# A fourth buffer of stacked attention operands, new orders of work on every engine, and a last expert in two halves

## The chip, the cores and the metric

The kernel runs on all 8 cores of one Trainium2 chip. The cores don't talk to each other: each has 8 of the 64 sequences of the batch. The metric is the time on the device of one execution, in microseconds, which the slowest core sets. TensorE is called PE, VectorE DVE, ScalarE ACT, GpSimd POOL and SyncE (which here only issues DMAs) SP.

## The reference

One decoder layer over x (64 sequences of 128 positions of 128 features): causal self-attention with 16 heads of 8 features, rotary angles and a bias that grows with distance; cross-attention to 120 keys; and a mixture of 16 experts, 4 of which count for each token, with 2 shared ones. The loop over all experts is dense: each is computed for each token.

```python
x = x + attn(layernorm(x))        # q, k = rope(x @ wq.T), rope(x @ wk.T)
                                  # softmax(q @ k.T / sqrt(8) + slope * (j - i), causal) @ v @ wo.T + bo
x = x + xattn(layernorm(x), ctx)  # softmax(x @ ctx.T / sqrt(128), masked) @ ctx @ W.T + b
n = layernorm(x)
h = einsum('td,edf->etf', n, gate_w); u = einsum('td,edf->etf', n, up_w)
y = einsum('etf,efd->etd', silu(h) * u, down_w)
x = x + einsum('etd,te->td', y, combine) + shared(n)   # combine: top 4 of 16 by group
```

## The kernel before

A core's 8 sequences are handled as 4 quarters of 2 sequences (`QUARTERS`), 8 batches of 1, and 2 chunks of 4 (512 tokens). Each engine follows a list of steps written out by hand (`TENSOR_ORDER`, `VECTOR_ORDER`, `SCALAR_ORDER`, `POOL_ORDER`); a step such as `S.24` is a letter code with a number, the same code stands in several engines' lists, and semaphores tie them together. An engine does its steps strictly in its own order. These are the codes that matter here:

- `A0`, `N1`: statistics and normalisation of a quarter of x (DVE L609 to L620, with a power on POOL, L398 and L400). `A1` transposes it, `AQ`, `AK`, `AV` make queries, keys and values; DVE rotates queries and keys (L652 to L658). `A3`, `B3`, `A4`, `B4` split each into three bf16 parts (`split`).
- SP copies the parts, six DMAs per quarter (L352), into one of three buffers of stacked operands, `stacks`. These have 120 rows: 64 causal rows that never change, 8 rows for each of six pairs of parts, and 8 of constant bias. The causal rows are filled once per buffer, by four copies from `mask_sb`, steps `FL.0` to `FL.11`: two on ACT (L492) and two on DVE (L333) for each buffer. Quarter 3 uses the buffer of quarter 0 again, so `stack(3)` in the DMA queue waits until the eight `T` of quarter 0 are done (`t_ps`).
- Attention of batch b runs in four units of four heads: `S` are scores on PE into bank `pS` (L873), of which DVE takes the row maxima (L672); `M` turns a batch's maxima into rows of the operands (POOL L447 copies, PE transposes, ACT writes `high` at L521, DVE writes `nm`); `T` are the scores transposed, less the maxima (L901, L902, bank `pT`), of which ACT takes exp (L532); `V` multiplies by the values (L916); `U` moves the sums out.
- `C1` to `C7` are, batch by batch, the rest of self-attention and all of cross-attention, with `N2` and `N3` the two normalisations between; `XB`, `XW`, `MK` are additions and masks on POOL for them. `FL`, `XB` and `MK` wait for little and can stand nearly anywhere.
- `L3` transposes a chunk's normalised tokens, `R` gives the router's logits, `K0` to `K3` is the choice of experts on DVE. `W` splits the weights of gate and up into a high part (ACT) and a low part `gate_l`, `up_l` (POOL L454), 18 steps on POOL, all ahead of the first expert.
- `E.i` is the first half of expert i (0 to 17 for chunk 0, 18 to 35 for chunk 1): three matmuls for gate and three for up of 512 columns each (L986 to L988), tanh on ACT (L572), two operations on DVE (L776, L782) that give `gb`. `F.i` is its second half: four sequences times `w_d` on PE (L999), four scaled copies on ACT (L588), two additions on POOL (L479) into `x2`. The last one, `F.35`, is added by DVE straight from PSUM in two halves (L791); an output DMA follows each. Experts 18 and on take turns between two sets of banks, since those of attention are free by then.
- `KW.n` are n matmuls on constants that nobody reads (L803). They stand where PE would be idle.

Of the kernel before, what the change touches and what calls it, by code (L numbers as in the profile page):

```python
# [65 lines left out]
BUFFERS = 3  # L66
# [5 lines left out]
def steps(table):  # L72
# [17 lines left out]
    A0.0 N1.0 A0.1 FL.2 FL.3 N1.1 AQ.0 AK.0 FL.6 A3.0 A0.2 A0.3 AQ.1 A4.0 N1.2 AK.1 N1.3 FL.7 FL.10 FL.11 A3.1 AK.2 AQ.2 S.0 S.1 A4.1 S.2 S.3 A3.2 S.4  # L90
# [1000 lines left out]
```

## Time and profile before

| | us |
|---|---|
| median of 3 runs (lowest, highest) | 183.38 (182.98, 183.66) |
| the profiled execution | 183.29 |
| its longest span, core 2 | 181.4 |
| spans of the other cores | 178.7 to 180.3 |
| PE busy on core 2 | 165.7 (91%) |
| DVE busy | 132.1 (73%) |
| ACT busy | 117.5 (65%) |
| POOL busy | 106.9 (59%) |

The span runs from the first to the last instruction of a core; the profiled execution's own time is 1.9 us above it. PE's busy time includes the warming matmuls, and matmuls overlap, so a busy PE is not one at its peak. Since the kernel passes through stages with different limits, the shares of the whole say little; the stretches have to be read one by one.

### The profile page before, as it was taken

How to read it: one execution, taken by the hardware profiler on the slowest of the kernel's cores; microseconds unless marked ns; L12 is line 12 of the kernel's file. 1: busy time of each engine (PE TensorE's matmuls, PEld its weight loads, DVE VectorE, ACT ScalarE, POOL GpSimd, SP SyncE). 2: the span in 40 equal slices, each digit the busy share in tenths (PEclk: the TensorE clock that was granted, in tenths of full speed). 3: DMA queues.
4: the chain of work that ended last, by engine and by line, in shares of the span. 5: the costliest groups of instructions: out<-in, count | busy, mean ns of one | idle time of the engine just before them, and what ended most of it. 6: DMA issues, size and time to landing. Idle time of an engine off the chain costs nothing.

```text
span 181.4 us, 4054 instructions; the slowest of 8 cores (178.7 to 181.4 us)
## 1 busy us (share of the span) xinstructions
PE 165.7 (91%) x1362; PEld 135.3 (75%) x1362; DVE 132.1 (73%) x351; ACT 117.5 (65%) x302; POOL 106.9 (59%) x185
## 2 busy tenths in 40 slices
PE   7987989999998798899999999999995999999972
PEld 6766867577676676578888888786985888888862
DVE  0789977898988768997846478669699846565651
ACT  2747884788764746446779766685662586685770
POOL 4426570477777949005895485977445256745763
PEclk9999999999999789999999999999999699999999
DMA  4843635736745300000000000000001000000001
GB/s 121 190 141 93 158 96 150 243 82 141 218 112 147 144 7 0 2 4 0 2 5 0 0 4 2 0 0 2 4 0 58 2 0 4 0 0 2 4 0 58
DMA packets 10748, 9.95 MB, mean 55 GB/s; under 512 B 1808, under 2 KB 10320, under 8 KB 10320
## 3 DMA queue, kind: packets, MB, share of 16 engines
q1 hardware_dynamic: 10032, 9.20, 18.6%
q10 hardware_dynamic: 696, 0.49, 0.9%
q8 instruction: 11, 0.18, 0.4%
q14 instruction: 9, 0.07, 0.1%
HBM read 5.99 MB, written 0.52 MB: 36 GB/s over the span
## 4 chain that ended last, share of the span: by engine, by line
PE 35%; issue 27%; POOL 16%; DVE 14%; ACT 3%; DMA 2%; POOLq 1%; DVEq 0%; ACTq 0%
POOL xw L479 8%; PE pY L999 5%; PE pS L873 4%; PE pV L916 4%; PE pX L796 4%; PE pT L902 3%; POOL rstd L400 3%; POOL up_l L454 3%; DVE xn L620 2%; DMA xl<-x_dram 2%; PE pT L901 2%; DVE stats L609 2%; DVE mx L672 2%; POOL mv L398 2%; PE pH L986 2%
## 5 line engine op out<-in xcount | busy, mean ns | idle before, releaser
L479 POOL TENSOR_TENSOR xw<-qr,xw 128x256 f32<-128x256 f32 x36 | 25.7, 732 | 20.5 <-ACT qr L590 10.7
L479 POOL TENSOR_TENSOR xw<-kr,xw 128x256 f32<-128x256 f32 x34 | 24.3, 733 | 13.9 <-ACT kr L588 13.4
L776 DVE SCALAR_TENSOR_TENSOR th<-th,pH 128x512 f32<-128x512 f32 x27 | 18.4, 683 | 15.2 <-ACT th L572 14.8
L999 PEld LDWEIGHTS pY<-w_d,xn1T 128*128 128x128 f32 x216 | 27.4, 191 | 2.0 <-issue 0.6
L999 PE MATMUL pY<-w_d,xn1T 128*128 128x128 f32 x216 | 28.8, 276 | 0.0
L672 DVE TENSOR_REDUCE mx<-pS 128x4 f32<-128x512 f32 x32 | 21.9, 684 | 5.7 <-PE pS L873 5.4
L532 ACT ACTIVATE PT<-pT 128x512 f32<-128x512 f32 x32 | 19.1, 596 | 10.7 <-PE pT L902 8.4
L588 ACT ACTIVATE qr<-pY,comb 128x128 f32<-128x128 f32 x64 | 18.2, 370 | 5.9 <-PE pY L999 3.6
L572 ACT ACTIVATE th<-pH 128x512 f32<-128x512 f32 x27 | 16.4, 606 | 6.6 <-PE pH L988 6.2
L782 DVE SCALAR_TENSOR_TENSOR xn1T<-th,pU 128x512 f32<-128x512 f32 x27 | 18.5, 687 | 1.5 <-PE pY L999 0.6
L902 PE MATMUL pT<-stacks 120*128 120x128 bf16 x128 | 15.6, 225 | 0.0
L400 POOL TENSOR_TENSOR rstd<-mv,mhalf 128x1 f32<-128x1 f32 (+1 forms) x20 | 12.2, 611 | 4.8 <-DVE mv L615 3.2
L873 PE MATMUL pS<-stacks 120*128 120x128 bf16 x128 | 13.1, 226 | 1.9 <-DVE mx L672 1.7
L398 POOL TENSOR_SCALAR mv<-mv 128x1 f32<-128x1 f32 (+1 forms) x19 | 5.2, 276 | 14.8 <-DVE mv L612 14.8
L803 PE MATMUL pV<-ones_r 128*128 128x256 f32 (+1 forms) x53 | 12.8, 387 | 1.0 <-POOL mone L390 1.0
L986 PE MATMUL pH<-x3h,gate_l 128*128 128x512 f32 x27 | 12.9, 477 | 0.7 <-POOL up_l L454 0.5
L873 PEld LDWEIGHTS pS<-stacks 120*128 120x128 bf16 x128 | 8.3, 101 | 6.0 <-DVE mx L672 3.5
L916 PE MATMUL pV<-PT,Vs 128*9 128x128 f32 x256 | 12.1, 275 | 0.6 <-ACT PT L532 0.6
L999 PE MATMUL pV<-w_d,xn1T 128*128 128x128 f32 x72 | 9.9, 281 | 3.0 <-DVE xn1T L782 3.0
L492 ACT ACTIVATE stacks<-mask_sb 64x2048 bf16<-64x2048 bf16 x6 | 11.3, 1897 | 2.0 <-DMA mask_sb<-mask_rows_dram 2.0
L902 PEld LDWEIGHTS pT<-stacks 120*128 120x128 bf16 x128 | 11.2, 102 | 1.2 <-issue 0.7
L776 DVE SCALAR_TENSOR_TENSOR th<-th,pS 128x512 f32<-128x512 f32 x9 | 6.2, 685 | 7.9 <-ACT th L572 7.8
(183 smaller groups left out, 420.5 us busy)
## 6 DMA issues: line engine op xcount, KB each, us to landing
stacks<-split SPq DMA_DIRECT2D x24, 128.0 KB
gate_raw<-gate_dram SPq DMA_DIRECT2D x1, 1152.0 KB, 8.3
up_raw<-up_dram SPq DMA_DIRECT2D x1, 1152.0 KB, 9.0
w_d<-down_dram SPq DMA_DIRECT2D x1, 1152.0 KB, 6.8
xl<-x_dram SPq DMA_DIRECT2D x4, 128.0 KB, 4.8
ctxs<-ctxT_dram SPq DMA_DIRECT2D x1, 480.0 KB, 6.7
stacks<-bias_rows_dram SPq DMA_DIRECT2D x3, 128.0 KB
out_dram<-xw SPq DMA_DIRECT2D x1, 256.0 KB, 2.3
```

Of the source, the lines that this page charges most:

```text
L400: pool.tensor_tensor(dst, var, mhalf[:, 0:var.shape[1]], ALU.pow).then_inc(signal, 1)
L479: pool.tensor_tensor(so_far, yw[e % 2][:, p * QB:(p + 1) * QB], so_far, ALU.add).then_inc(s.acc_ok, 1)
L532: act.activation(PT[:, i % 2, :], pT[:, :], ACT.Exp).then_inc(s.p_ok, 1)
L588: last = act.activation(yw[i % 2][:, q, :], bank[:, q * SEQ:(q + 1) * SEQ], ACT.Copy, scale=comb[:, m, q, e:e + 1])
L672: dve.reduce_max(mx[:, b % 2, u * HU:(u + 1) * HU], pS[:, :].rearrange("p (j k) -> p j k", j=HU), AX.X).then_inc(s.mx_ok, 1)
L776: dve.scalar_tensor_tensor(act_a[:, i % 2, :], th[:, i % 2, :], 1.0, H_BANK[SECOND[i]][:, :], ALU.add, ALU.mult).then_inc(s.a_ok, 1)
L782: dve.scalar_tensor_tensor(gb[:, i % 2, :], act_a[:, i % 2, :], 0.5, U_BANK[SECOND[i]][:, :], ALU.mult, ALU.mult).then_inc(s.g_ok, 1)
L873: last = pe.matmul(pS[:, j * SEQ:(j + 1) * SEQ], Qs[b // QB][0:ROWS, h, seq], Ks[b // QB][0:ROWS, h, seq], start=True, stop=True)
L902: last = pe.matmul(cols, Ks[b // QB][0:ROWS, h, seq], Qs[b // QB][0:ROWS, h, seq], start=b >= BY_CHOICE, stop=True)
L916: last = pe.matmul(pV[j * TILE:j * TILE + VC, u * SEQ:(u + 1) * SEQ], Vs[:, b // NB, b % NB, u * HU + j, :], PT[:, i % 2, j * SEQ:(j + 1) ...
L986: pe.matmul(bank, lo[:, e, :], x3h[:, m], start=True, stop=False)
L999: last = pe.matmul(Y_BANK[SECOND[i]][:, q * SEQ:(q + 1) * SEQ], gb[:, i % 2, q * SEQ:(q + 1) * SEQ], w_d[:, e, :], start=True, stop=True)
```

## The change

Three things are changed. There are four buffers of stacked operands in place of three, so each quarter has its own. The fourth needs its causal rows and its bias rows too: `FL.12` and `FL.13` on ACT, `FL.14` and `FL.15` on DVE, and `bias(3)`, one DMA. The last expert's first half (E.35) is done for 256 tokens and then for the other 256: each half has its own product, tanh and DVE operations; the second half uses the banks `pX0` and `pX1`, and its product with `w_d` goes to `pS`. And all four lists of steps are written anew, in which the warming matmuls are 67 instead of 59.

```diff
-BUFFERS = 3
+BUFFERS = 4
...
+        def columns_of(i):
+
+            if i < CHUNKS * ALL_E - 1:
+                return [(i + 1, slice(0, W), H_BANK[SECOND[i]], U_BANK[SECOND[i]], Y_BANK[SECOND[i]])]
+            return [(i + 1, slice(0, QW), pS, pT, pV), (i + 2, slice(QW, W), pX0, pX1, pS)]
...
             stack(2)
+            bias(3)
             sp.dma_start(up_raw[:, :, :], up).then_inc(s.up_in, 16)
...
-                    act.activation(th[:, i % 2, :], H_BANK[SECOND[i]][:, :], ACT.Tanh, scale=0.5).then_inc(s.th_ok, 1)
+                    for nth, cols, h_bank, u_bank, y_bank in columns_of(i):
+                        act.wait_ge(s.h_ps, nth)
+                        act.activation(th[:, i % 2, cols], h_bank[:, cols], ACT.Tanh, scale=0.5).then_inc(s.th_ok, 1)
...
-                    pe.wait_ge(s.g_ok, i + 1)
...
+                    for nth, cols, h_bank, u_bank, y_bank in columns_of(i):
+                        pe.wait_ge(s.g_ok, nth)
+                        for q in range(cols.start // SEQ, cols.stop // SEQ):
+                            last = pe.matmul(y_bank[:, q * SEQ:(q + 1) * SEQ], gb[:, i % 2, q * SEQ:(q + 1) * SEQ], w_d[:, e, :], start=True, stop=True)
+                        last.then_inc(s.y_ps, 1)
```

Of the tables one line each shows the kind of change, here where DVE's list comes to the first maxima:

```diff
-    A0.0 N1.0 A0.1 FL.2 FL.3 N1.1 AQ.0 AK.0 FL.6 A3.0 A0.2 A0.3 AQ.1 A4.0 N1.2 AK.1 N1.3 FL.7 FL.10 FL.11 A3.1 AK.2 AQ.2 S.0 S.1 A4.1 S.2 S.3 A3.2 S.4
+    A0.0 N1.0 A0.1 N1.1 AQ.0 AK.0 A0.2 A3.0 A0.3 A4.0 AQ.1 N1.2 AK.1 FL.2 FL.3 N1.3 FL.6 FL.7 A3.1 AK.2 AQ.2 S.0 A4.1 S.1 S.2 A3.2 S.3 AK.3 S.4 M.0
```

DVE at the very start, in the kernel before: statistics of quarter 0, its normalisation (L620), statistics of quarter 1, two fills (COPY), the normalisation of quarter 1, and its first rotations.

```order
L620 TENSOR_SCALAR xn<-xl,mv,rstd 128x128 x2
L609 BN_STATS stats<-xl 128x6 x2
L612 BN_AGGR mv<-stats 128x2 x2
L333 COPY stacks<-mask_sb 64x8x256 x2
L620 TENSOR_SCALAR xn<-xl,mv,rstd 128x128 x2
L652 TENSOR_TENSOR qr<-pU,q_sb 128x256
```

The same place after:

```order
L629 TENSOR_SCALAR xn<-xl,mv,rstd 128x128 x2
L618 BN_STATS stats<-xl 128x6 x2
L621 BN_AGGR mv<-stats 128x2 x2
L629 TENSOR_SCALAR xn<-xl,mv,rstd 128x128 x2
L661 TENSOR_TENSOR qr<-pU,q_sb 128x256
```

The two fills are gone from between statistics and normalisation; they now stand behind the rotation of quarter 1's keys (AK.1).

ACT ahead of `high` of M.0, in the kernel before (the fills are those of the second and third buffer; `split` are parts of queries and keys):

```order
L484 ACTIVATE split<-qr 128x256
L492 ACTIVATE stacks<-mask_sb 64x8x256
L484 ACTIVATE split<-qr 128x256
L484 ACTIVATE xn1T<-pH 128x256
L484 ACTIVATE split<-kr 128x256
L484 ACTIVATE split<-qr 128x256
L484 ACTIVATE split<-kr 128x256
L492 ACTIVATE stacks<-mask_sb 64x8x256 x2
L521 ACTIVATE high<-pX 32x128
```

The same place after:

```order
L500 ACTIVATE stacks<-mask_sb 64x8x256
L492 ACTIVATE split<-kr 128x256
L492 ACTIVATE split<-qr 128x256
L492 ACTIVATE xn1T<-pH 128x256
L500 ACTIVATE stacks<-mask_sb 64x8x256
L492 ACTIVATE VWs<-pX 120x512
L492 ACTIVATE split<-kr 128x256
L500 ACTIVATE stacks<-mask_sb 64x8x256
L529 ACTIVATE high<-pX 32x128
```

The last two fills ahead of `high` are those of the fourth buffer; those of the third stand further up, each behind a split.

POOL between the last powers of `N3` and the first expert, in the kernel before:

```order
L400 TENSOR_TENSOR rstd<-mv,mhalf 128x1
L447 COPY mx<-mx 128x16
L454 TENSOR_TENSOR up_l<-up_raw,up_h 128x256 x6
L479 TENSOR_TENSOR xw<-qr,xw 128x256 x2
```

The same place after:

```order
L408 TENSOR_TENSOR rstd<-mv,mhalf 128x1
L439 TENSOR_TENSOR xl<-xl,rows_sb 128x256 x2
L462 TENSOR_TENSOR up_l<-up_raw,up_h 128x256 x3
L455 COPY mx<-mx 128x16
L462 TENSOR_TENSOR up_l<-up_raw,up_h 128x256
L487 TENSOR_TENSOR xw<-qr,xw 128x256 x2
```

Two of the six low parts have moved up, and two additions to `xl` (`XB.2`, `XB.3`) stand in their place.

## Rows read from the trace of the kernel before

**Rows 1.** Spans and mean granted PE clock of two cores.
```profile
core 2: 181.4 us, clock 0.980
...
core 6: 178.7 us, clock 0.995
```

**Rows 2.** Stretches of core 2: length, busy PE, PEld, DVE, ACT, POOL, clock, DMA.
```profile
16.40:28.90 12.50, 10.29 (x76) 8.57 (x76) 10.81 (x25) 9.33 (x15) 7.51 (x12) 1.00 0.50 128
29.80:40.20 10.40, 10.01 (x152) 6.99 (x150) 8.68 (x18) 7.33 (x16) 4.81 (x9) 1.00 0.58 169
40.20:55.50 15.30, 15.02 (x218) 11.09 (x218) 13.44 (x38) 11.86 (x29) 10.94 (x22) 1.00 0.53 142
...
72.70:85.00 12.30, 11.22 (x99) 8.70 (x100) 10.90 (x49) 6.01 (x15) 1.61 (x3) 1.00 0.01 2
85.00:137.00 52.00, 50.99 (x382) 42.59 (x379) 37.60 (x96) 36.92 (x113) 36.97 (x62) 1.00 0.01 2
...
60.00:65.00 5.00, 4.72 (x33) 4.12 (x32) 3.32 (x9) 3.00 (x11) 3.98 (x8) 0.66 0.11 46
```

**Rows 3.** Waits of SP's DMA queue: us in total, times, longest.
```profile
SPq L350 <- ACT split L484: 15.7, 5, 6.5
...
SPq L352 <- PE pT L902: 0.5, 1, 0.5
```

**Rows 4.** PE in order of time (start, us, what): warming matmuls, then S.24.
```profile
57.29 1.19 PE L803 MATMUL pU<-ones_r 128*128 128x256 f32 x8
59.66 0.38 PE L873 MATMUL pS<-stacks 120*128 120x128 bf16 x4 [1.18 <-DVE mx L672]
```

**Rows 5.** DVE and POOL in order of time, around the first fills.
```profile
7.53 1.25 DVE L333 COPY stacks<-mask_sb 64x2048 bf16<-64x2048 bf16 x2
7.70 1.13 POOL L398 TENSOR_SCALAR mv<-mv 128x2 f32<-128x2 f32 x1 [1.40 <-DVE mv L612]
9.67 0.60 DVE L620 TENSOR_SCALAR xn<-xl,mv,rstd 128x128 f32<-128x128 f32 x2 [0.88 <-POOL rstd L400]
...
14.58 0.23 POOL L398 TENSOR_SCALAR mv<-mv 128x2 f32<-128x2 f32 x1 [1.98 <-DVE mv L612]
```

**Rows 6.** ACT in order of time, from FL.4 to `high` of M.0 (parts).
```profile
14.47 1.89 ACT L492 ACTIVATE stacks<-mask_sb 64x2048 bf16<-64x2048 bf16 x1
16.75 0.36 ACT L484 ACTIVATE Vs<-pH 128x256 f32<-128x256 f32 x1
...
24.27 3.69 ACT L492 ACTIVATE stacks<-mask_sb 64x2048 bf16<-64x2048 bf16 x2
28.88 0.27 ACT L521 ACTIVATE high<-pX 32x128 bf16<-32x128 f32 x1 [0.92 <-PE pX L886]
```

**Rows 7.** DVE groups from 29.8 to 40.2 us: busy, mean ns, idle before them.
```profile
L672 DVE TENSOR_REDUCE mx<-pS 128x4 f32<-128x512 f32 x8 | 5.5, 689 | 1.9 <-PE pS L873 1.8
L658 DVE TENSOR_TENSOR kr<-kr,rope_b 128x256 f32<-128x256 f32 x1 | 0.4, 424 | 0.0
```

**Rows 8.** POOL and PE in order of time at E.0, core 2; last E.0 of core 6.
```profile
68.09 4.59 POOL L454 TENSOR_TENSOR up_l<-up_raw,up_h 128x256 fp32r<-128x256 f32 x6
72.74 0.50 PE L986 MATMUL pH<-x3h,gate_l 128*128 128x512 f32 x1 [0.52 <-POOL up_l L454]
...
71.33 0.50 PE L986 MATMUL pH<-x3h,gate_l 128*128 128x512 f32 x1 [0.52 <-POOL up_l L454]
```

**Rows 9.** PE in order of time: F.19 and what ended its wait.
```profile
139.07 1.33 PE L999 MATMUL pV<-w_d,xn1T 128*128 128x128 f32 x8 [1.98 <-DVE xn1T L782]
```

**Rows 10.** The end of the last two experts on all engines, in order of time.
```profile
174.80 0.65 ACT L572 ACTIVATE th<-pS 128x512 f32<-128x512 f32 x1
176.95 1.16 PE L999 MATMUL pV<-w_d,xn1T 128*128 128x128 f32 x8 [1.03 <-DVE xn1T L782]
177.18 1.40 POOL L479 TENSOR_TENSOR xw<-qr,xw 128x256 f32<-128x256 f32 x2 [0.38 <-ACT qr L588]
178.15 0.90 DVE L791 TENSOR_TENSOR xw<-pV,xw 128x256 f32<-128x256 f32 x2 [1.25 <-PE pV L999]
```

More of the change, by code:

```diff
@@ L87 @@
+    C1.7 E.12 C2.7 F.11 C3.7 E.13 C4.6 F.12 C4.7 C5.6 C5.7 E.14 C6.6 C6.7 F.13 C7.6 C7.7 E.15 F.14 E.16 L3.1 F.15 E.17 R.1 F.16 E.18 E.19 F.17 E.20
+    F.18 F.19 E.21 E.22 F.20 F.21 E.23 E.24 F.22 F.23 E.25 E.26 F.24 E.27 F.25 F.26 E.28 E.29 F.27 E.30 F.28 E.31 F.29 E.32 F.30 F.31 E.33 E.34 F.32
+    F.33 E.35 F.34 F.35
 """)
 VECTOR_ORDER = steps("""
[L90 removed]
@@ L978, in _ @@
                         pe.wait_ge(s.x3_ok, m + 1)
-                    for banks, hi, lo, free, done, over in ((H_BANK, gate_h, gate_l, s.a_ok, s.h_ps, s.mx_ok), (U_BANK, up_h, up_l, s.g_ok, s.u_ps, s.p_ok)):
-                        bank = banks[SECOND[i]][:, :]
-                        if past is not None:
-                            pe.wait_ge(free, past + 1)
-                        elif SECOND[i]:
-                            pe.wait_ge(over, UNITS)
-                        pe.matmul(bank, lo[:, e, :], x3h[:, m], start=True, stop=False)
-                        pe.matmul(bank, hi[:, e, :], x3l[:, m], start=False, stop=False)
-                        pe.matmul(bank, hi[:, e, :], x3h[:, m], start=False, stop=True).then_inc(done, 1)
+                    for nth, cols, h_bank, u_bank, y_bank in columns_of(i):
+                        if nth > CHUNKS * ALL_E:
+                            pe.wait_ge(s.r_ok, 2 * CHUNKS)
+                        for bank, hi, lo, free, done, over in ((h_bank[:, cols], gate_h, gate_l, s.a_ok, s.h_ps, s.mx_ok), (u_bank[:, cols], up_h, up_l, s.g_ok, s.u_ps, s.p_ok)):
+                            if past is not None:
+                                pe.wait_ge(free, past + 1)
+                            elif SECOND[i]:
+                                pe.wait_ge(over, UNITS)
+                            pe.matmul(bank, lo[:, e, :], x3h[:, m, cols], start=True, stop=False)
+                            pe.matmul(bank, hi[:, e, :], x3l[:, m, cols], start=False, stop=False)
+                            pe.matmul(bank, hi[:, e, :], x3h[:, m, cols], start=False, stop=True).then_inc(done, 1)
                 if step == "F":
@@ L997, in _ @@
                         pe.wait_ge(s.uc_ok, BATCH)
-                    for q in range(NB):
-                        last = pe.matmul(Y_BANK[SECOND[i]][:, q * SEQ:(q + 1) * SEQ], gb[:, i % 2, q * SEQ:(q + 1) * SEQ], w_d[:, e, :], start=True, stop=True)
-                    last.then_inc(s.y_ps, 1)
+                    for nth, cols, h_bank, u_bank, y_bank in columns_of(i):
+                        pe.wait_ge(s.g_ok, nth)
+                        for q in range(cols.start // SEQ, cols.stop // SEQ):
+                            last = pe.matmul(y_bank[:, q * SEQ:(q + 1) * SEQ], gb[:, i % 2, q * SEQ:(q + 1) * SEQ], w_d[:, e, :], start=True, stop=True)
+                        last.then_inc(s.y_ps, 1)
 BY_DIM = [h * HD + d for d in range(HD) for h in range(HEADS)]
```

67 lines of the change are left out of this document (32 added, 35 removed).

## The prediction

> **What bounds the kernel now.** I read the spans of the cores first, then busy time by stretch, then what the instructions at the edges of each stretch waited for. The profiled execution took 183.29 us with a longest span of 181.4 us, on core 2, so 1.9 us lie around the span; the median of the runs shown, 183.38, is 0.1 above it. Every sum below is made against 183.3. The reader is to see in [rows 1] that core 2 is not typical: core 6 ends at 178.7 us with a granted clock of 0.995, core 2 needs 181.4 us at 0.980. Its clock fell at 60 to 65 us (mean 0.66 of 2.4 GHz, so mostly the half level of 1.2 GHz) [rows 2].
>
> The stretches differ in their bound. Up to 29.6 us, the first `T`, it is a chain through DVE, PE, ACT and POOL. From 29.8 to 55.5 us the scores, maxima, `T` and `V` of the first half take turns, with DVE busy 22.1 of 25.7 us (8.68 of 10.4, then 13.44 of 15.3) and the others waiting for each other [rows 2]. From there to 72.7 us the last batches of the first half go through C1 to C7 one step after the other. From 72.7 to 85 us DVE is the bound (10.90 of 12.3 us): it chooses the experts of the first half between the first E steps. From 85 to 137 us PE is full (50.99 of 52 us) [rows 2], and but for one wait, at 137 us, it stays so to the end. What is gained ahead of 85 us is kept as far as PE's remaining work is not made longer.
>
> **The change, part by part.** The buffer: the fourth stack frees SP from waiting until T.7 has run. That wait was 0.5 us in all, where the largest of that queue, for the split operands themselves, was 15.7 [rows 3]. S.24, the first to read the fourth quarter, starts at 59.66 us, and what ended its wait of 1.18 us was a row maximum on DVE [rows 4]. In the new order S.24 stands behind C3.3 again, on PE and on DVE; the eight warming matmuls that stood ahead of it now stand between S.24 and S.25, and S.25 gets the wait. So the buffer alone is worth 0. It costs four fills: two on ACT at 1.9 us (two in a row take 3.69) and two on DVE at 0.63 (two take 1.25) [rows 5, 6], and one DMA on SP, which waits for splits afterwards anyway: 0.
>
> The start: DVE's first two fills stood between the statistics of quarter 1 and its normalisation. Beside them POOL's addition took 1.13 us where the same form takes 0.23; the normalisation came 0.84 us after it, at 9.67 us [rows 5]. Without the two it comes at 7.70+0.23+0.84, 8.8 us: 0.9 earlier. DVE also has four fills ahead of its first maximum instead of six, so that one comes at least 0.9 us earlier. But T.0 also needs `high` of M.0 from ACT, and there the change adds FL.12 and FL.13, 3.7 us (A3.2 goes behind it and B4.2 ahead of it, which are alike). FL.4 began at 14.47 us and `high` at 28.88, 14.4 us [rows 6]; in the last 12.5 of them ACT was busy 9.33 [rows 2], so 3.2 us were idle and 11.2 work. Now it is 11.2+3.7-0.36 (AV.0, which now stands ahead of FL.4), 14.5 us, from a start at 13.6, 0.9 us earlier with what precedes it. Without a gap `high` comes at 28.1 us. I allow a gap of 0.1: **-0.7**. The bounds are -0.8 (ACT can't be faster) and +1.0 (1.8 us of the 3.2 idle now stay, since they lie between steps that DVE and PE release). I take a value near the low end because fills wait for nothing and are interleaved with the steps that wait.
>
> The turn of S, T and V: between S.5 and C1.3 DVE has four fills more (2.5 us) and, as S.23 now stands ahead of C1.3, one maximum more (0.69, at a pace of 0.6), and one rotation less (AK.3, three operations of 0.42 us at a pace of 0.35 [rows 7], now ahead of S.4). That is 2.5+0.6-1.1, 2.0 us more, against 25.7-22.1, 3.6 us of idle time [rows 2]. The bounds are 0 and 2.0 us; I take **+0.3**, nearer the low end, as the idle time exceeds the load, but not 0, as a maximum behind a fill holds back the next scores.
>
> C1 to L3: the same steps in nearly the same order, with N3.0 (one DVE operation) now right ahead of C1.3: 0, bounds -0.3 and +0.5.
>
> The first expert, E.0, waits 0.52 us for POOL's last `up_l`. Now six of them, 4.59 us, follow the last power of N3 and the copy of M.6 [rows 8]. After, four of them stand there and two additions to `xl` of the same size (128x256): the same count of the same work. Two `up_l` were moved up, two XB came in their place. **-0.1**, bounds -0.3 and 0.
>
> Routing and experts: C1.4 goes from ahead of `x3l` on DVE to behind E.2, which relieves the stretch that DVE bounds by two small operations; C2.4 and C3.4 on PE go from ahead of E.3 to behind it, where PE is full. These are small and opposite: **0**, with bounds of one maximum, 0.7, to either side. From E.15 to F.19 the order is as before, and with it the DVE steps of routing and PE's wait of 1.98 us for `gb` of E.19 [rows 9]: 0. Eight warming matmuls more are 0.15 us each (eight took 1.19 [rows 4]), 1.2 us if nothing hides them; each stands ahead of a wait: 0.
>
> The end: the tanh of E.35 begins at 174.80 us, when ACT is through with F.33, and it will in halves too. Two tanh and two pairs of DVE operations of half the length give the first half of `gb` at about 175.9 us and the second at about 176.9, as the whole now; the first four of the last PE products run meanwhile, so the others end at 177.5 instead of 178.11. But DVE's last additions also need POOL's sums of F.34, and POOL has these from 177.18 to 178.58 us; DVE's pair starts at 178.15 and takes 0.45 each, so the second starts at 178.60, level with both [rows 10]. F.34 stays where it is on PE, ACT and POOL, so the second addition stays at 178.6 us. Only the first leaves 0.2 us earlier, whose DMA is not the last. **0**, bounds -0.4 and +0.2 (twelve matmuls of 256 columns for six of 512).
>
> Sum: 183.3-0.7+0.3-0.1, **182.8 us**, 0.3% less. A measurement of this kernel tells about 0.5%, 0.9 us, from no change.
>
> **A rule against the trace.** In [rows 5] POOL's addition lasts 1.13 us beside DVE's fills, 0.23 alone. The Trainium skill (SBUF — State Buffer, section Who interferes with whom) says that a DVE copy in a two-port mode holds the ports it shares with GpSimd for the whole instruction and the other is blocked. By that rule, with which the row agrees, the late fills block POOL as the first ones did; the rival below has its price from the row.
>
> **The rivals.** Faster: the start gains 0.8 us, the fills hide in DVE's idle time, and routing and end give 0.4 each. That is 183.3-0.8-0.1-0.4-0.4, 181.6 us. If core 2's fall of the clock at 60 us is gone too, it is 1.4 us less: E.0 starts at 72.74 us there and at 71.33 on core 6, which has no fall [rows 1, 8]. That gives 180.2. For it speaks that the fall is not in every core; against it, that the idle time ahead of it stays, now before S.25.
>
> Slower: the fills on ACT ahead of `high`. It decides from the point at which over 0.8 us of ACT's present gaps stay. With 1.8 us of them `high` comes at 29.9 us, everything behind it follows, half of DVE's 2.0 us more comes on top, and the time is 183.3+1.0+1.0-0.1, 185.2 us. For it speaks that the gaps were waits for DVE and PE; against it, that the third buffer's two fills stood as a block of 3.69 us [rows 6] and now fill gaps.
>
> Slower, by the ports: a late fill holds POOL's copy of the maxima by up to 0.9 us (1.13 less 0.23) at M.1 and M.2, and the `T` behind each: 182.8+1.8, 184.6 us. Against it: right behind S.7 and S.11, on which these copies wait, the new order has AQ.3 and C1.0 on DVE, not a fill.
>
> No effect: the buffer frees no wait that counted, and the orders trade alike for alike: 183.3 us.
>
> **How the numbers follow.** The forecast, with a range of its own of 182.5 to 183.2 us, has 0.34, no effect 0.08; both are within 0.5%. Faster has 0.35 (the fall gone too is a small part of it). Slower has 0.15 by ACT and 0.08 by the ports. From 181.0 to 184.8 us holds 8 in 10: it leaves out 180.2 and the worst of the slower ones, and takes in the bounds of the sum, 183.3-0.8-0.3-0.3-0.7 (181.2) below and, above, any one of the upper bounds (184.5 with that of the start or of DVE), not two together.
>
> **What would show it.** After: POOL's addition near 7.7 us at 0.23 us; `high` of M.0 on ACT at 28.2 us (over 28.9: the slower rival); the first `T` at 28.9 instead of 29.6; DVE over 90% busy from 29 to 40 us; E.0 still waiting for `up_l`, at about 70.8 us on cores without a fall of the clock; the wait of 1.98 us at 137 us unchanged; and DVE's last addition starting with the end of POOL's F.34. What would make it wrong: E.0 over 1.5 us earlier on the undisturbed cores, a last addition that doesn't wait for POOL, or falls of the clock in other cores or stretches than before.

## The result and the profile after

The kernel after takes 184.82 us (median of four runs, 184.55 to 185.75), the kernel before 183.18 us in the same comparison (182.50 to 183.66). The ratio is 1.0099 with an interval of [1.0061, 1.0138]: 1% slower. The forecast was 182.8, its range ended at 184.8, and slower had a chance of 0.23.

In some executions the clock of the cores of one die (0 to 3, or 4 to 7) stays lower for long and the time is some per cent longer: they are in the medians given below and not in the ratios, and where before has 185.00 us they are most of both sides, so those medians are not compared with others.

The profiled execution took 184.71 us. Spans and granted clock of all cores:

```profile
core 0: 182.7 us, clock 0.995
core 1: 180.3 us, clock 0.997
core 2: 181.6 us, clock 0.976
core 3: 182.0 us, clock 0.976
core 4: 179.9 us, clock 0.995
core 5: 182.1 us, clock 0.978
core 6: 180.3 us, clock 0.997
core 7: 180.2 us, clock 0.995
```

Three things lie on top of each other here. Core 0 got its second quarter of `x` late and normalised it 2.4 us later than the others. Cores 2, 3 and 5 had a fall of the clock near 140 us, and another at 16 to 17 us, which no core of before has. What remains is the change itself: core 6 went from 178.7 us [rows 1] to 180.3. To separate them I use a core whose quarters came in time and whose clock did not fall between 21 us and E.15, and count from its first row of statistics on DVE (4.67 us on core 4 before, 3.92 after), which takes out the difference in the loads. Those of three_early, c47_early, late_from_e11 and turn_warm have a fall near 17 us, which moved their first T by 0.06 us at most. The table holds the start of some steps so counted, each read from the trace; E.i is the first product of an expert on PE, L3.0 the transposes ahead of the first. The kernels below the first two are experiments.

| kernel (core) | first T on ACT | L3.0 | E.0 | E.3 | E.7 | E.11 | E.15 |
|---|---|---|---|---|---|---|---|
| before (4) | 25.78 | 63.10 | 66.90 | 77.78 | 90.86 | 103.81 | 116.00 |
| after (4) | 25.58 | 62.83 | 66.96 | 78.23 | 91.24 | 104.69 | 117.30 |
| late_of_before (4) | 25.57 | 62.83 | 66.94 | 77.88 | 90.95 | 103.91 | 116.09 |
| late_of_after (4) | 25.79 | 63.13 | 66.93 | 77.49 | 90.54 | 103.99 | 116.60 |
| three_early (4) | 25.63 | 62.89 | 67.01 | 77.63 | 90.68 | 104.13 | 116.74 |
| c47_early (0) | 25.64 | 62.89 | 67.01 | 78.28 | 91.26 | 104.71 | 117.94 |
| late_from_e11 (4) | 25.57 | 62.83 | 66.96 | 77.56 | 90.62 | 106.13 | 118.30 |
| after_three (4) | 25.58 | 62.50 | 66.61 | 77.89 | 90.86 | 104.31 | 116.97 |
| turn_warm (4) | 25.58 | 63.35 | 66.35 | 77.27 | 90.33 | 103.27 | 115.45 |

After is 0.2 us ahead at the first T, 0.27 ahead at L3.0, level at E.0 (0.06 us behind), and 1.30 behind at E.15. So the loss arises between E.0 and E.15: 0.38 us of it by E.3, in the stretch that the prediction gave to DVE, and the rest in the one that [rows 2] showed as full on PE. Cores without a fall end 1.48 us later than before's (core 4: 175.97 against 174.49), so 0.2 us are added behind E.15, as long as the clock stays up.

The rows of after that answer to those of before are from core 4. POOL and DVE at the first statistics [rows 5]: the addition is short now, and the normalisation of quarter 1 comes 4.32 us after the first statistics (5.20 before).

```profile
7.16 0.24 POOL L406 TENSOR_SCALAR mv<-mv 128x2 f32<-128x2 f32 x1 [1.41 <-DVE mv L621]
7.48 0.72 POOL L408 TENSOR_TENSOR rstd<-mv,mhalf 128x2 f32<-128x2 f32 x1
```

ACT from FL.4 to `high` and the first T [rows 6], parts:

```profile
12.79 3.70 ACT L500 ACTIVATE stacks<-mask_sb 64x2048 bf16<-64x2048 bf16 x2
...
26.20 1.89 ACT L500 ACTIVATE stacks<-mask_sb 64x2048 bf16<-64x2048 bf16 x1
28.00 0.25 ACT L529 ACTIVATE high<-pX 32x128 bf16<-32x128 f32 x1
29.50 0.60 ACT L540 ACTIVATE PT<-pT 128x512 f32<-128x512 f32 x1 [1.24 <-PE pT L912]
```

The windows that answer to [rows 2], in the same columns:

```profile
16.00:28.00 12.00, 10.52 (x79) 8.64 (x78) 11.05 (x25) 11.04 (x15) 5.18 (x7) 1.00 0.52 128
29.30:39.70 10.40, 10.40 (x156) 7.76 (x154) 9.17 (x19) 8.09 (x18) 3.08 (x6) 1.00 0.59 176
...
84.00:136.00 52.00, 51.35 (x380) 41.85 (x379) 37.06 (x94) 36.52 (x112) 34.36 (x59) 1.00 0.01 2
```

PE in order of time at E.0 and behind it, which answers to [rows 8], and at F.19, which answers to [rows 9]:

```profile
70.88 0.47 PE L998 MATMUL pH<-x3h,gate_l 128*128 128x512 f32 x1 [0.38 <-DVE x3l L730]
...
72.98 0.40 PE L912 MATMUL pT<-stacks 120*128 120x128 bf16 x4 [0.50 <-ACT PT L540]
73.31 0.62 PE L926 MATMUL pV<-PT,Vs 128*9 128x128 f32 x16
74.50 0.40 PE L912 MATMUL pT<-stacks 120*128 120x128 bf16 x4 [0.56 <-ACT PT L540]
...
138.55 0.68 PE L1012 MATMUL pV<-w_d,xn1T 128*128 128x128 f32 x4 [2.08 <-DVE xn1T L792]
```

E.0 waits for DVE's low half `x3l` and no longer for POOL's `up_l`. Behind it, T.22 and T.23 wait for ACT's exponential, since ACT now does E.0's tanh ahead of T.21. DVE's last two additions [rows 10] both wait for POOL:

```profile
176.49 0.42 DVE L801 TENSOR_TENSOR xw<-pV,xw 128x256 f32<-128x256 f32 x1 [1.12 <-POOL xw L487]
177.17 0.42 DVE L801 TENSOR_TENSOR xw<-pS,xw 128x256 f32<-128x256 f32 x1 [0.26 <-POOL xw L487]
```

The wait of PE ahead of the new fall near 16 us, for the normalisation of quarter 2 (N1.2), on core 3:

```profile
16.10 0.57 PE L806 MATMUL pH<-q_sb,xn 128*128 128x128 f32 x2 [1.92 <-DVE xn L629]
```

The same in the kernel before, on core 4:

```profile
17.87 0.41 PE L796 MATMUL pH<-q_sb,xn 128*128 128x128 f32 x2 [1.23 <-DVE xn L620]
```

### The profile page after: what moved, and what is told of

Same layout as the page of the kernel before. It is cut to its first block, busy times and chain, and to the rows that moved or that the text cites. A ratio compares the mean times of both kernels' runs of the same rounds, so it can differ in the third digit from the quotient of the medians.

```text
span 182.7 us, 4093 instructions; the slowest of 8 cores (179.9 to 182.7 us)
## 1 busy us (share of the span) xinstructions
PE 165.6 (91%) x1376; PEld 133.6 (73%) x1376; DVE 132.6 (73%) x355; ACT 120.6 (66%) x305; POOL 105.0 (57%) x185
## 4 chain that ended last, share of the span: by engine, by line
PE 40%; issue 27%; DVE 11%; POOL 10%; DMA 4%; ACT 4%; SPq 1%; POOLq 1%; DVEq 0%; ACTq 0%
POOL xw L487 7%; PE pY L1012 7%; PE pV L926 5%; DMA xl<-x_dram 4%; PE pX L806 4%; PE pS L883 4%; PE pT L912 3%; PE pT L911 3%; PE pH L998 2%; DVE xn L629 2%; POOL rstd L408 2%; PE pH L1000 2%; PE pH L999 2%; PE pU L1000 2%; PE pU L998 2%
## 5 line engine op out<-in xcount | busy, mean ns | idle before, releaser
L500 ACT ACTIVATE stacks<-mask_sb 64x2048 bf16<-64x2048 bf16 x8 | 15.1, 1897 | 2.2 <-DMA mask_sb<-mask_rows_dram 2.2
L912 PE MATMUL pT<-stacks 120*128 120x128 bf16 x128 | 15.1, 220 | 1.1 <-ACT PT L540 1.1
L406 POOL TENSOR_SCALAR mv<-mv 128x1 f32<-128x1 f32 (+1 forms) x19 | 4.4, 230 | 17.2 <-DVE mv L621 17.2
L883 PE MATMUL pS<-stacks 120*128 120x128 bf16 x128 | 12.6, 221 | 1.8 <-DVE mx L681 1.5
L597 ACT ACTIVATE kr<-pY,comb 128x128 f32<-128x128 f32 x32 | 9.2, 377 | 6.1 <-PE pY L1012 5.6
L998 PE MATMUL pH<-x3h,gate_l 128*128 128x512 f32 x27 | 12.6, 467 | 0.6 <-DVE x3l L730 0.4
L912 PEld LDWEIGHTS pT<-stacks 120*128 120x128 bf16 x128 | 10.4, 98 | 3.1 <-ACT PT L540 1.8
L1012 PE MATMUL pV<-w_d,xn1T 128*128 128x128 f32 x68 | 9.4, 280 | 2.6 <-DVE xn1T L792 2.4
L813 PEld LDWEIGHTS pV<-ones_r 128*128 128x128 f32 x53 | 10.0, 228 | 2.4 <-POOL mone L398 1.0
```

The source lines that it names most:

```text
L597: last = act.activation(yw[i % 2][:, q, :], bank[:, q * SEQ:(q + 1) * SEQ], ACT.Copy, scale=comb[:, m, q, e:e + 1])
L813: pe.matmul(bank[:, 0:cols].rearrange("p (j k) -> p j k", k=128), ones_r[:, :], ones_r[:, :].unsqueeze(1).broadcast_to([128, cols // 128, ...
L883: last = pe.matmul(pS[:, j * SEQ:(j + 1) * SEQ], Qs[b // QB][0:ROWS, h, seq], Ks[b // QB][0:ROWS, h, seq], start=True, stop=True)
L912: last = pe.matmul(cols, Ks[b // QB][0:ROWS, h, seq], Qs[b // QB][0:ROWS, h, seq], start=b >= BY_CHOICE, stop=True)
L998: pe.matmul(bank, lo[:, e, :], x3h[:, m, cols], start=True, stop=False)
L1012: last = pe.matmul(y_bank[:, q * SEQ:(q + 1) * SEQ], gb[:, i % 2, q * SEQ:(q + 1) * SEQ], w_d[:, e, :], start=True, stop=True)
```

## The experiments

A diff of a table shows one place of PE's list; where only a stretch is exchanged, the sentence says which. "Before" beside a time is the kernel before in the same comparison.

**late_of_before and late_of_after.** The four lists are cut at the first expert step and the parts are combined.

```diff
-    ... R.0 T.21 M.6 E.0 T.22 V.20 V.21 T.23 E.1 V.22 C1.4 F.0 V.23 T.24 E.2
+    ... R.0 T.21 M.6 C1.4 E.0 T.22 V.20 V.21 V.22 C2.4 T.23 E.1 F.0 V.23 T.24 C3.4
```

> The kernel after, with the orders of before on all four engines from the first expert step on (what before had ahead of it comes first: PE does C1.4, and ScalarE T.21 and MD.6, ahead of E.0). Theory L: the loss arises from the order between E.0 and E.15, so from E.0 to F.19 this takes 66.3 us as before (67.7 in the kernel after), and the time is 183.0 to 183.5. Rival B, the fourth buffer, its fills or the halves cost the time wherever the steps stand: 184.8, unchanged. Rival K, the two kernels differ by the granted clock alone: the distance from E.0 to F.19 stays 67.7 and the time 184.8.

Measured 182.68 us, before 183.48, ratio 0.9972 [0.9948, 0.9995]; E.0 to E.15 took 49.15 us in place of 50.34 (before 49.10), and E.0 to F.19 66.5 in place of 67.7. So the order from E.0 on is the loss, with C1.4, T.21 and MD.6 counted in, which before has ahead of E.0 (MD.6 is a DMA that ACT issues for M.6), and neither buffer nor fills nor halves. The time is 0.3 us below the range that was expected, though core 4, without a fall, ends where before's does (174.60 us behind the first statistics, 174.49): the section on the prediction takes this up under the clock.

> The kernel before (three buffers, last expert whole), with only the orders behind the first expert step taken from the kernel after; C1.4, T.21 and MD.6 stay ahead of E.0. Theory L: 0.5 (C1.4 stays early) to 1.4 us slower than before, 183.8 to 184.7. Rivals B and K: 183.2 as before.

Measured 184.11 us, before 183.48, ratio 1.0035 [1.0001, 1.0070]; E.0 to E.15 took 49.67 us. With C1.4, T.21 and MD.6 ahead of E.0, half of the loss is there, 0.57 of 1.24 us, within what was expected.

**three_early.** The kernel after with just those three steps ahead of E.0 again.

```diff
-    ... R.0 T.21 M.6 E.0 T.22 V.20 V.21 T.23 E.1 V.22 C1.4 F.0
+    ... R.0 T.21 M.6 C1.4 E.0 T.22 V.20 V.21 T.23 E.1 V.22 F.0
```

> The kernel after with three steps put ahead of E.0 again: C1.4 (TensorE, VectorE), T.21 and MD.6 (ScalarE). In the run with before's late orders the distances were E.0 to E.3 10.95 us (after 11.27), E.7 to E.11 12.95 (after 13.45), E.11 to E.15 12.19 (after 12.61); in the run with after's late orders but these three early, E.0 to E.3 was 10.57 and the other two 13.45 and 12.6. Theory L (the loss has two parts, a wait for the exponential at T.22 and T.23, and the places of the C steps behind E.4): E.0 to E.3 becomes 10.6 and E.0 to E.15 49.7 in place of 50.34, with E.0 itself at most 0.1 later; 184.2. Rival: C1.4's 0.45 us only changes its place, E.0 comes 0.45 later and the time stays 184.8.

Measured 184.17 us, before 183.68, ratio 1.0037 [1.0013, 1.0061]. E.0 to E.3 took 10.62 us in place of 11.27, E.0 to E.15 49.73, and E.0 came 0.05 later only. This is what the theory had, and its rival is refuted. C1.4's own work of 0.44 us thus went into a wait that was there anyway, and one of the two waits for the exponential was gone.

**c47_early and late_from_e11** look for the other 0.6 us. In after C5.7 stands right behind C4.7 and C5.6, while its operand is still being copied by ACT: of the rows below (core 4) the first is C4.7 and the second C5.6, and the third, C5.7, begins 0.53 us behind the second, where two such matmuls take 0.14 in late_of_before (core 4, before E.14).

```profile
117.20 0.33 PE L806 MATMUL pX<-q_sb,xn 128*128 128x128 f32 x1
117.36 0.38 PE L954 MATMUL pX<-ctxs,xn2T 128*128 128x120 f32 x2
117.89 0.48 PE L954 MATMUL pX<-ctxs,xn2T 128*128 128x120 f32 x2
118.13 0.48 PE L998 MATMUL pH<-x3h,gate_l 128*128 128x512 f32 x1
```

But before's order has a wait in its stead, for DVE at C4.7 (late_of_before, core 4), so C5.7's 0.39 us are not what the order loses there:

```profile
113.67 0.33 PE L806 MATMUL pX<-q_sb,xn 128*128 128x128 f32 x1 [0.43 <-DVE xn L629]
```

```diff
-    C1.7 E.12 C2.7 F.11 C3.7 E.13 C4.6 F.12 C4.7 C5.6 C5.7 E.14
+    C1.7 E.12 C2.7 F.11 C3.7 E.13 C4.6 C4.7 F.12 C5.6 C5.7 E.14
```

> The kernel after with one step moved on TensorE: C4.7 ahead of F.12, so that F.12 stands between C4.7 and C5.7 while ScalarE copies C4.7's result. Theory: C5.7 no longer waits some 0.4 us for that copy, E.11 to E.15 takes 12.2 in place of 12.61 and everything behind is 0.4 earlier, 184.4. Rival: C4.7 waits as long for VectorE's xn of N2.7, E.11 to E.15 stays 12.6 and the time 184.8.

Measured 185.15 us, before 183.07, ratio 1.0113 [1.0078, 1.0148]. The wait for the copy is gone (C5.6 and C5.7 together go by in 0.37 us), but C4.7 now waits longer for DVE than it saved, and E.11 to E.15 took 13.23 us in place of 12.61. Core 0:

```profile
117.86 0.33 PE L806 MATMUL pX<-q_sb,xn 128*128 128x128 f32 x1 [0.90 <-DVE xn L629]
118.03 1.07 PE L1012 MATMUL pY<-w_d,xn1T 128*128 128x128 f32 x8
118.93 0.60 PE L954 MATMUL pX<-ctxs,xn2T 128*128 128x120 f32 x4
119.30 0.48 PE L998 MATMUL pH<-x3h,gate_l 128*128 128x512 f32 x1
```

The rival had this wait, but not its length: it left E.11 to E.15 at 12.6. For late_from_e11 the lists of three_early are cut at E.11, and before's follow:

```diff
-    ... C7.5 F.9 C1.6 E.11 C2.6 F.10 C3.6 C1.7 E.12 C2.7 F.11 C3.7 E.13
+    ... C7.5 F.9 C1.6 C1.7 C2.6 E.11 F.10 C2.7 C3.6 C3.7 E.12 C4.6 F.11 C5.6 E.13
```

> The kernel after with C1.4, T.21 and MD.6 ahead of E.0 (184.17 us in its own run) and before's orders from E.11 on, so that C1.7 and C2.6 stand ahead of E.11 and a step of the experts stands between C5.6 and C5.7 again. Of the 0.92 us that E.7 to E.15 took longer there than in the order of before (26.06 for 25.14), 0.42 lay behind E.11. Theory (each C step whose predecessor stands just ahead of it waits for the copy between them): E.7 to E.15 takes 25.6, and the time is 183.7. Rival (all of the loss lies ahead of E.11, the rest is work that only changed its place): 26.0 and 184.2. Second rival (all of it lies behind): 25.2 and 183.3.

Measured 187.18 us, before 185.00, ratio 1.0111 [0.9997, 1.0224]. Behind E.11 the 12.17 us of before came back, but E.7 to E.11 took 15.51: PE reached C1.7 before ACT had copied the last group of attention sums, which stood behind a copy of F.9 there (core 4):

```profile
110.22 0.66 PE L806 MATMUL pX<-q_sb,Uc 128*128 128x128 f32 x4 [1.28 <-ACT Uc L492]
```

Theory and rivals all missed. In c47_early as here a step of PE went ahead of the place at which its releaser stood on another engine's list. Where the 0.6 us lie is told in part by a comparison of three_early with late_of_before, core 4, which do the same 391 matmuls from E.0 to E.15. The waits that the trace shows are shorter in three_early, 0.89 us against 1.79, and the stretch is 0.58 longer all the same. What grew are distances between the starts of short matmuls, waits left out: the 96 of V take 3.99 us in 11 groups against 3.64 in 7, the eight of C5 and the eight of C7 1.06 each against 0.75. No run tries this by itself, so the cause of the 0.6 us stays open.

**buffer_alone, buffer_early and after_three: the fourth buffer.**

```diff
-BUFFERS = 3
+BUFFERS = 4
...
-    A4.2 T.3 VW.1 T.4 U.0 T.5 W.0 T.6 B3.3 C2.0 M.2 T.7 A3.3 U.1 T.8 W.1
+    A4.2 T.3 VW.1 T.4 FL.12 U.0 T.5 W.0 T.6 B3.3 C2.0 M.2 T.7 A3.3 U.1 T.8 FL.13 W.1
```

> The kernel before with the fourth buffer, its bias rows and its four fills (two on ScalarE behind T.4 and T.8, two on VectorE behind S.10 and S.11), all other orders as before. Recorded step: the buffer alone is worth 0, the fills 0 to 1.9 us if they lie on the path: 183.3 where they are covered. Theory L: 183.2 to 183.8. Rival B (the buffer or its fills cost): 184.8 or more.

Measured 188.87 us, before 183.48, ratio 1.0287 [1.0249, 1.0326]: theory L missed widely, and rival B had it. On ACT a fill stands as 1.90 us between the copies that PE waits for (core 4):

```profile
36.54 1.90 ACT L493 ACTIVATE stacks<-mask_sb 64x2048 bf16<-64x2048 bf16 x1
38.34 0.58 ACT L485 ACTIVATE Uc<-pV 128x512 f32<-128x512 f32 x1
38.82 0.58 ACT L533 ACTIVATE PT<-pT 128x512 f32<-128x512 f32 x1
```

E.0 starts 70.82 us after the first statistics on core 7, the one without a fall of the clock, in place of 66.90: 3.9 us for fills whose work is 5.1 (3.8 on ACT, 1.3 on DVE). The seven other cores show falls that begin between 38 and 51 us, which go with the rest of the 5.4 us between the medians. The same kernel with ACT's two fills ahead of M.0, one behind A1.3 and one right ahead of M.0:

> The kernel before with the fourth buffer and its four fills, the two on ScalarE now ahead of the first maximum's M.0 (one behind A1.3, one just ahead of M.0), as in the kernel after; the two on VectorE behind S.10 and S.11. With them behind T.4 and T.8 the time was 188.9 (T.0 to T.8 14.8 us in place of 11.7, T.8 to M.4 15.4 in place of 13.9). Theory: ScalarE sets the pace from T.0 to the fourth maximum, so a fill costs its 1.9 us there and less ahead of M.0, where it waits for VectorE and TensorE anyway: T.0 to M.4 back to 25.6 plus at most 1.26 for VectorE's fills, M.0 0 to 1.9 later, 183.3 to 186. Rival: the stacked rows' extra bank or bias DMA slow the stretch, T.0 to M.4 stays near 30 and the time 188.

Measured 186.28 us, before 183.68, ratio 1.0145 [1.0107, 1.0182]; the first T comes 27.44 us after the first statistics (25.78), E.0 at 69.58 (core 4, without a fall). By the medians half of the cost is gone (2.6 us in place of 5.4), by E.0 a third (2.7 in place of 3.9), and the time is 0.3 us above the range expected. 1.66 us are left ahead of the first T for ACT's two fills, and 1.0 between it and E.0, where DVE's two are.

```diff
-BUFFERS = 4
+BUFFERS = 3
```

> The kernel after with three buffers in place of four: no bias rows and no fills for a fourth, SyncE waits for T.7 before it stacks the last quarter. All orders as in the kernel after. Recorded step: the wait that goes is 0.5 us long and ends nothing, so the distance from first statistics to M.0 shows the two fills on ScalarE (up to 3.8 us if they were on the path, 0 if covered), and behind T.7 nothing moves by more than 0.2: 184.8, or 184.2 if the fills cost what N1.1's gain of 0.88 lost on its way to M.0 (0.32 left). Rival, the fourth buffer gains what the recorded prediction gave it not: the last quarter's S.24 comes late and the time is 185.3 or more.

Measured 184.59 us, before 183.68, ratio 1.0055 [1.0026, 1.0083]; not to be told from after by its interval. `high` comes 23.42 us after the first statistics in place of 24.08, and the first T not at all earlier: ACT's two fills of after are hidden there. DVE's two are not wholly: L3.0 and E.0 come 0.33 and 0.35 earlier without them, and the end 0.34 (core 4). So the fourth buffer frees nothing that counts and costs 0.3 us on cores without a fall, which is within the interval of the medians.

**first_fills: why the start gained so little.** The kernel before with DVE's first two fills moved.

```diff
-    A0.0 N1.0 A0.1 FL.2 FL.3 N1.1 AQ.0 AK.0 FL.6 A3.0 A0.2 A0.3 AQ.1 A4.0 N1.2 AK.1 N1.3
+    A0.0 N1.0 A0.1 N1.1 AQ.0 AK.0 FL.6 A3.0 A0.2 A0.3 AQ.1 A4.0 N1.2 AK.1 FL.2 FL.3 N1.3
```

> The kernel before with one edit: VectorE's fills FL.2 and FL.3 stand behind AK.1 and not ahead of N1.1, so that the pair of fills no longer stands between statistics and normalisation of the first quarter. Recorded step: N1.1 0.9 earlier (in after 0.88, M.0 only 0.32 earlier). If the chain from N1.1 to M.0 sets the start, M.0 comes 0.9 earlier and the time is 182.3; if it is the chain by way of the third and fourth quarter or the k-side copies on ScalarE, M.0 comes 0 to 0.3 earlier and the time is 182.9 to 183.2.

Measured 185.49 us, before 183.68, ratio 1.0113 [1.0069, 1.0157]. N1.1 came 0.88 us earlier, and the first T 1.1 later: between statistics and normalisation the two fills had covered a part of DVE's own wait for POOL (1.17 us without them), behind AK.1 they stand in a full list. Neither theory had that. The 1.1 is core 5's. PE then waited for AQ.2's result (2.51 us on core 4), and on four cores the wait was followed by a fall of the clock. The same stretch on core 4, with a fall, and on core 5, without:

```profile
24.00:28.00 4.00, 3.47 (x11) 2.78 (x12) 1.99 (x4) 3.52 (x4) 1.52 (x3) 0.57 0.34 92
```

```profile
24.00:28.00 4.00, 2.87 (x20) 2.38 (x21) 2.90 (x6) 2.92 (x4) 2.12 (x4) 1.00 0.39 98
```

**last_whole: the halves.**

```diff
-            if i < CHUNKS * ALL_E - 1:
+            if i < CHUNKS * ALL_E:
```

> The kernel after with its last expert whole again. The recorded prediction has 0 for the halves, since the last addition waits for GpSimd's F.34 (1.12 us in the trace of after): 184.8 under every theory; if the halves gain something that is hidden in the sum, up to 0.3 us slower.

Measured 184.53 us, before 183.48, ratio 1.0070 [1.0044, 1.0096]: the halves change nothing that the interval could show. From F.19 to the last instruction the core without a fall takes 41.35 us, and those of after 41.3 to 41.4.

**warm_gap, warm_before, warm_after: the clock at F.19.** In F.19 PE waits for the output bank first, then multiplies ones into it, and then waits for DVE's product.

```diff
+                    if i == 19:
+                        warm(Y_BANK[SECOND[i]], 8, W)
```

> The kernel after with before's orders from E.0 on (182.68 us in its own run), and one more edit: in F.19, between its wait for the output bank and its wait for VectorE's product (2.08 us long), TensorE multiplies ones into the bank 8 times (128x512, some 0.22 us each, 1.8 in all). In every run so far the cores whose granted clock fell stood behind this wait (windows 136 to 144 at 0.58 to 0.95), 1.3 to 1.9 us longer than the undisturbed ones. Theory: the idle engine brings the fall, so no core falls at 136 to 144, F.19 starts no later, and the slowest core loses 1.0 to 1.8 us less: 181.0 to 181.8. Rival: the fall comes from elsewhere and stays: 182.7, or later by up to 0.3 where the filler delays F.19.

Measured 184.06 us, before 185.00, medians that say nothing on the time expected. On cores 4 to 7 the longest span was 179.1 to 179.9 us over the eight executions, and 179.8 to 181.1 over before's eleven. In the trace no core's clock fell from 136 to 144 us.

> The kernel before with one edit: F.19 waits for its output bank first, multiplies ones into it 8 times (1.8 us) and only then waits for VectorE's product. With the orders of before behind the halves this took the clock's fall at 136 to 144 us from all eight cores (0.58 to 0.95 there in nearly every core without it). Theory: the slowest core of before loses 1.0 to 1.9 us of fall, 181.3 to 182.2 for 183.4. Rival: the filler only moves the fall or delays F.19, 183.2 or more.

Measured 181.73 us, before 183.07, ratio 0.9934 [0.9913, 0.9956].

> The kernel after with the same edit at F.19. If the clock's fall costs both kernels alike, this is 1.0 to 1.9 us under the kernel after, 183.0 to 183.8, and still 1.4 us over the kernel before with that edit. If a part of the loss of 1.6 us was the clock (rival), the distance to that run shrinks to under 1.0.

Measured 182.98 us, before 183.07, ratio 0.9997 [0.9975, 1.0018]. The kernel before has a fall there on four of eight cores. Core 7 of it, the windows, and F.19 in order of time:

```profile
136.00:140.00 4.00, 2.02 (x13) 1.80 (x13) 3.73 (x15) 0.60 (x1) 1.41 (x2) 0.93 0.22 66
140.00:144.00 4.00, 4.00 (x16) 3.23 (x15) 3.28 (x15) 2.28 (x6) 0.96 (x2) 0.64 0.01 2
```

```profile
138.01 1.16 PE L999 MATMUL pV<-w_d,xn1T 128*128 128x128 f32 x8 [1.99 <-DVE xn1T L782]
```

Core 7 of warm_before, the same two views:

```profile
136.00:140.00 4.00, 3.84 (x21) 3.04 (x20) 3.76 (x16) 0.76 (x2) 1.43 (x2) 1.00 0.21 66
140.00:144.00 4.00, 3.69 (x25) 3.21 (x25) 3.28 (x13) 2.74 (x10) 1.08 (x2) 1.00 0.00 2
```

```profile
135.66 2.07 PE L803 MATMUL pV<-ones_r 128*128 128x512 f32 x8
137.89 1.16 PE L1001 MATMUL pV<-w_d,xn1T 128*128 128x128 f32 x8 [0.16 <-DVE xn1T L782]
```

F.19 still starts with DVE's product, but from 136 to 144 us the clock stays at 2.4 GHz on all eight cores. The two kernels with the ones differ by 1.25 us, about the loss between E.0 and E.15 (1.24). The rest of the 1.64 between the medians of after and before is too small for their intervals.

**turn_of_before, turn_three, turn_warm: the start kept, the rest as before.** The lists of before follow from L3.0 on, a little ahead of E.0.

```diff
-    ... T.19 L3.0 S.29 V.18 T.20 V.19 KW.1 S.30 R.0 T.21 M.6 E.0
+    ... T.19 V.18 V.19 L3.0 S.29 M.6 C1.4 T.20 S.30 R.0 T.21 E.0
```

> The kernel after with before's orders from the first residual's transposes on (TensorE from L3.0, VectorE from S.29, ScalarE from T.18, GpSimd from its first F step). Against the run with before's orders from E.0 (182.68), VectorE does the low half x3l ahead of S.30 again and TensorE M.6 ahead of T.20. Theory: L3.0 to E.0 goes from 4.12 us back to 3.80 and the time is 182.3 to 182.5. Rival: GpSimd's low half of the up weights arrives no earlier than 66.9 us behind the first statistics (it ended the wait of E.0 in before), so E.0 stays and the time is 182.7.

Measured 188.70 us, before 185.00, ratio 1.0131 [1.0045, 1.0218]. Both theory and rival missed. M.6 on PE waited for POOL, where its copy still stood behind three pieces of `up_l`, and on seven of eight cores the clock fell behind that wait. On core 3, which had no fall there, E.0 came at 67.76 us, 0.8 later than in after. Core 6, PE, then the window:

```profile
70.90 0.40 PE L896 MATMUL pV<-q_sb,mx 128*32 128x128 f32 x1 [1.40 <-POOL mx L455]
```

```profile
72.00:76.00 4.00, 4.00 (x24) 3.81 (x23) 2.92 (x9) 1.53 (x4) 0.00 (x0) 0.50 0.00 0
```

> The kernel before this one in the list with three buffers in place of four (no fills and no bias rows for a fourth). In the orders of after, three buffers gave L3.0 at 62.48 in place of 62.83 us behind the first statistics and changed nothing else: so 0 to 0.35 us faster than with four, 182.0 to 182.5. If the fourth buffer does gain once the later orders are sound: 182.8 or more.

Measured 188.19 us, before 185.00, with the same wait in it, so the time says nothing on the buffer; L3.0 comes 0.38 us earlier (core 6: 62.99 against 63.37), as with three buffers in after_three.

> The kernel after with before's orders from L3.0 on, GpSimd's from its XB.2 on, so that its copy for M.6 stands ahead of the last up_l pieces (in turn_of_before TensorE's M.6 waited 1.40 us for it), and with the ones at F.19. Theory: no wait at M.6, E.0 at 66.6 to 66.9 us behind the first statistics (66.95 in after), E.0 to E.15 49.1 (50.34 in after), no fall at F.19: 180.8 to 181.6, about 1 % under the kernel before. Rival: E.0 waits for another piece of up_l and stays at 67.0 or later, with a fall of the clock behind it: 182.5 or more.

Measured 181.37 us, before 183.07, ratio 0.9903 [0.9870, 0.9937]: it beats both kernels, as expected. POOL's copy for M.6 now stands ahead of the last four `up_l`, PE shows no wait from L3.0 to E.0, and E.0 comes 0.55 us earlier than before. Core 4:

```profile
68.81 0.27 PE L896 MATMUL pV<-q_sb,mx 128*32 128x128 f32 x1
...
70.93 0.47 PE L998 MATMUL pH<-x3h,gate_l 128*128 128x512 f32 x1
```

## Why the prediction failed

**The step that failed** is "Routing and experts: small and opposite: 0, with bounds of one maximum, 0.7, to either side". It measured +1.24 us from E.0 to E.15, outside its own bounds. I counted the operations that changed sides and priced them by their durations. The order cost more than the operations: T.22 and T.23 waited 0.50 and 0.56 us for an exponential that now stood behind E.0's tanh on ACT, where before has one such wait; C1.4's 0.44 us left a place where PE waited and went to one where it was full. Together these are some 0.6 us of the 1.24, shown by three_early. The other 0.6 lie behind them with no longer waits in the trace, and their cause is open. Two of my readings failed with the step: from 72.7 to 85 us I had looked at DVE as the bound and not at what PE and ACT wait for, and behind 85 us, where PE is full, I had counted only the steps that changed sides, not those that changed neighbours.

**The start** was right in its first step and wrong behind it. POOL's addition at 0.24 us and N1.1 0.88 us earlier came as forecast (0.9). The term for `high` was -0.7 and measured -0.32; the first T gained 0.20. ACT was busy 11.04 of the last 12 us ahead of `high`, and from FL.4's start to `high` it took 15.2 us where I had 14.5: 0.7 of its gaps stayed where I had allowed 0.1. FL.4 started 1.1 us earlier, not 0.9, which made up for a part. And `high` was not what set the first T: after_three had it 0.66 earlier still and the first T where it was. The T also need `nm` from DVE, which stands there behind the maximum of S.4. It starts 24.74 us after the first statistics before, 24.54 after and 24.54 in after_three, so the 0.20 us that the first T gained are DVE's. The rows are of core 4, before and then after:

```profile
29.41 0.33 DVE L684 SCALAR_TENSOR_TENSOR nm<-high,late_sb,pX 32x128 bf16<-32x128 bf16 x1
```

```profile
28.46 0.33 DVE L693 SCALAR_TENSOR_TENSOR nm<-high,late_sb,pX 32x128 bf16<-32x128 bf16 x1
```

The rival by ACT's fills had the right doubt, but its price (+1.0) was not paid.

**The turn of S, T and V** (+0.3): from the first T to L3.0 37.32 us before and 37.25 after, so -0.07, with four fills more on DVE. DVE was busy 9.17 of 10.4 us, 88%, where I had said over 90. The ports' rival gave 184.6, near the result, but no time was lost where it put it: it is refuted by place, not by number.

**E.0** (-0.1, still waiting for `up_l`): wrong. It waited 0.38 us for `x3l`, which DVE does behind S.30 now, and L3.0 to E.0 grew from 3.80 to 4.13 us, so the 0.27 gained so far were gone. I had followed POOL alone through the turn. turn_warm against warm_gap shows the worth of that turn by itself: 3.00 us from L3.0 to E.0 against 4.12, and E.0 0.6 us earlier.

**The buffer** and **the end** (0 each): the end was right, by last_whole. The fourth buffer freed nothing, as forecast; its two fills on DVE cost 0.3 us (after_three), which the sum had under the turn. The wait at F.19 stood at 2.08 us, as forecast (1.98). The eight more warming matmuls (0) were not tried by themselves.

**The clock.** The sum was made against core 2 with its fall at 60 us. Core 2 had a second one behind F.19, as had the slowest core in 11 of the 14 profiled executions without the ones; [rows 9] pointed at it (F.19 took 1.33 us there, 1.16 on core 7) and I took it as a wait of fixed price. The Trainium skill (TensorE: Matmul & The Clock Gate, section HAM oscillation — how this bites in real kernels) describes a clock that drops when the engine waits between bursts of matmuls, in a kernel that waits longer, for DMAs. The windows of core 7 above agree that it drops, here at 0.64 behind a wait of 1.99 us.

The change moved three falls, and the sum had a term for none of them. Behind F.19 a fall costs more in the new order: from F.19 to the last instruction before takes 41.2 to 41.3 us on cores without one and 42.3 to 42.4 with one, after 41.3 to 41.4 and 42.9. Before's order behind F.19 wins back 0.5 us of the fall and after's nothing; late_of_before (42.3 to 42.4) and last_whole (42.8 to 42.9) bear this out. At 60 us the fall is gone, which the faster rival had at 1.4 us: of the 96 cores profiled with after's start (with four buffers or three) none shows a fall between 54 and 69 us, of 48 with before's start, or little changed, three do, and core 2 lost 1.38 us by it at L3.0 (64.48 against 63.10 on core 4). Of 75 executions of before, those of the comparisons with 183.07, 183.48 and 183.68 us, the slowest core shows a clock of 0.980 or 0.981 in 44, as core 2 did with its two falls. It is likely, though the trace shows it in one execution only, that before's medians hold this fall and late_of_before's does not, which would make up the 0.8 us between them. Near 16 us there is a new fall: on three cores of after, on 62 of the 96 with its start and on none of the 48 with before's. It stands at a wait for N1.2 that grew from 1.23 to 1.92 us. In after it moved the first T by 0.12 us at most, elsewhere by up to 0.5 (turn_three, core 1: 26.04). Falls in other stretches than before were on my own list of signs that the prediction is wrong.

## What to carry to other kernels

Where an engine is full, price a new order by each step's releaser, not by the durations of what moved: look at what stands right ahead of it on its own list and where its producer now stands on the others. A filler has no fixed price: one of ACT's fills of 1.9 us cost nothing in after, 0.8 ahead of M.0 in buffer_early (1.66 for two), and by an estimate some 1.5 among the T in buffer_alone (the 3.9 us there less the 1.0 that DVE's two cost in buffer_early, for two). And a wait of 2 us on PE can cost another 1.1 to 1.6 us by the clock behind it; multiplying ones during the wait is a cheap test, and here the best single edit.

## What I had not expected of the hardware

Whether the clock falls at a wait differs from core to core in one execution: behind the wait of 2.0 us at F.19 it fell on four of eight cores before, on three after, on seven in last_whole. With the ones in it, it fell on none of 32 (four profiled executions of eight cores). In turn_of_before a wait of 1.40 us at M.6, among shorter ones around it, was followed by 0.50 on core 6 and by no fall on core 3. With the ones the median was 1.3 us lower before (183.07 to 181.73) and 1.8 after (184.82 to 182.98, from two comparisons); by place such a fall cost 1.1 and 1.6 us. So what a fall costs depends on the order of work behind it.
